# Windowed attention's row maxima applied on VectorE and through the bias of ScalarE's exponentials, and the weights of the tile before turned between two projections

## The chip, the cores and the metric

The kernel runs on one core of a Trainium2 chip. The metric is the device time of one execution in microseconds; lower is better. One execution of the kernel before was also profiled, and all rows below are of that execution.

## The reference

The reference is a two-layer model on x of shape (8, 512, 128). Layer 0 adds a retention branch and a six-deep transformer branch to x; layer 1 adds a softmax attention and a ternary MLP. All of the change lies in the transformer branch, which is about three quarters of the time:

```python
for i in range(6):                       # DEPTH
    x = attn_layer(shift_tokens(x), Wqkv[i], q_scale[i], k_scale[i], Wo[i]) + x
    x = ffn_layer(shift_tokens(x), ...) + x
# attn_layer: q, k, v = x @ Wqkv (3 x 1024), 16 heads of 64; q, k l2-normalized, scaled, rotated
# local_attention, window 32, each window looks at itself and at the one before it:
sim = einsum('bhwie,bhwje->bhwij', bq, bk2) * 8.0
sim = where(mask, -max, sim); attn = softmax(sim, -1)     # 64 columns per row
out = einsum('bhwij,bhwje->bhwie', attn, bv2)             # then @ Wo
```

## The kernel before, in words

`transformer_stage` writes out one program for each engine by hand. The unit of work is a tile of 128 tokens: 4 tiles a sequence (TPS), 8 sequences (SEQS), 6 layers, so 192 tiles, and one period t for each of them. In period t every engine works on several tiles at once: the scores and the softmax of tile t, the projections of tile t + 2, the turning of q and k and the projection of v of tile t + 1, the weighing of the values of tile t - 1, the turning of the result of tile t - 2. Work of a whole sequence comes once in four periods. In this text the periods are named by t modulo 4: **P0**, the gate period (the MLP's hidden layer, `job(t, 4)`), **P1** (the MLP's output, `job(t, 5)`, and an output projection), **P2** (the mean, `job(t, 2)`), **P3** (the variance and an output projection). The order on each engine is the order of the calls in its loop over t; nothing reorders it, and the engines are tied by counting semaphores.

The softmax of a tile of 128 query rows and 16 heads by 64 keys stands in two PSUM banks, PS[0] and PS[1] (even and odd heads, 8 heads by 64 columns each). Before the change a row's maximum is handled by TensorE:

- `score` (L1490, L1497) puts mask and q.k into PS; it waits for the exponentials of the tile before (`exp_done`).
- `maximum` (VectorE, L1694) writes the 16 negated maxima of each row to `nmx`.
- `turn_max` (TensorE, L1507) turns nmx into a PSUM bank, `copy_max` (ScalarE, L1812) copies it to `mt`, and `shift` (TensorE, two matmuls, L1515) spreads it back over PS with a constant 0/1 matrix `pick` and so subtracts it.
- `exponentials` (ScalarE, one instruction of 1024 columns, L1819) writes `pw`; `weights_across` (TensorE, 8 transposes, L1525) turns pw in the same period, `copy_weights` (L1826) copies it to `pt`, `sum_weights` (VectorE, L1700 and L1702) gives the reciprocal row sums.

Around them stand `project` (L1455: three matmuls for each 512 columns of q or k), `square` (ScalarE, L1800), `rotate` (VectorE, L1674 and L1677), `sum_squares` (L1685), `turn_result` (L1550) with `copy_result` (L1833) and `low_result` (L1718), `weigh` (L1541) with `normalize` (L1710), `turn_qk` (L1558) with `copy_qk` (L1844), `project_v` (L1455) with `copy_v` (L1806), `hidden` (L1590), `mlp_output` (L1597) with `final` (L1750), `mean` (L1576), `variance` (L1581), `output` (L1569).

All turned results, and those of hidden, mlp_output, mean, variance and output, go through two banks, PT[0] and PT[1], in strict turn: the list `turns` fixes the sequence, and `emptied` makes TensorE wait until the occupant two turns back was read. `project(t+2, 2)` and `(t+2, 3)` wait for rotations 0 and 1 of that tile (the same PK banks), `project_v(t+1, 0)` and `(t+1, 1)` for rotations 2 and 3.

Of the kernel before, what the change touches and what calls it, by code (L numbers as in the profile page):

```python
# [22 lines left out]
CH = 512  # L23
# [1051 lines left out]
def transformer_stage(nc, ps, sem, w, xa, ones, eps, ident, first):  # L1075
# [6 lines left out]
    with ExitStack() as c:  # L1082
# [21 lines left out]
        pick = sb("pick", [32, 2, PAIRS], F32R)  # L1104
# [13 lines left out]
        nmx = sb("nmx", [128, 128])  # L1118
        mt = sb("mt", [32, TILE], F32R)
# [18 lines left out]
        pick_ready = sem("tr_pick_ready")  # L1138
# [24 lines left out]
        mt_ready = sem("tr_mt_ready")  # L1163
# [30 lines left out]
        CONST_LOADS = 16 * 4  # L1194
# [12 lines left out]

        def layer_of(n):
            return n // (SEQS * TPS)

        turns, use = [], {}
        for t in range(FIRST_PERIOD, PERIODS):
            if is_tile(t):
                turns.append(("max", t))
            if is_tile(t - 2):
                turns += [("on", t - 2, 0), ("on", t - 2, 1)]
            if job(t, 5) is not None:
                turns.append(("out", job(t, 5)))
            if is_tile(t):
                turns += [("pt", t, 0), ("pt", t, 1)]  # L1220
# [12 lines left out]
            if half(t) is not None:  # L1233
                turns.append(("wo", half(t)))
# [3 lines left out]
        def emptied(pe, turn):  # L1238
# [16 lines left out]
            elif what == "max":  # L1255
                pe.wait_ge(mt_ready, m + 1)
# [20 lines left out]
        with nc.Block() as block:  # L1277

            @block.sync
            def _(sp):  # L1280
# [63 lines left out]
                sp.dma_start(hb[0:32, 0, 0:2 * PAIRS], w["c_pick"]).then_inc(const_loaded, 16)  # L1344
# [20 lines left out]
            def _(pool):  # L1365
# [60 lines left out]
                for t in range(FIRST_PERIOD, PERIODS):  # L1426
                    if job(t, 4) is not None:
                        layer_norm(job(t, 4))
                    if is_tile(t + 1):
                        refine(t + 1)  # L1430
                        scale(t + 1, 0)
                        scale(t + 1, 1)
# [17 lines left out]
            def _(pe):  # L1450
# [52 lines left out]

                def turn_max(n):
                    emptied(pe, ("max", n))
                    pe.wait_ge(max_done, 2 * n + 2)
                    nc.tensor.transpose(bank(("max", n))[:, 0:128], nmx[:, :], ident[:, :]).then_inc(turn_done, 1)  # L1507

                def shift(n):

                    pe.wait_ge(mt_ready, n + 1)
                    if n == 0:
                        pe.wait_ge(pick_ready, 1)
                    for e in range(2):
                        last = nc.tensor.matmul(PS[e], mt[:, :],  # L1515
                                                pick[:, e, :].unsqueeze(2).broadcast_to([32, PAIRS, 2 * WIN]), start=False, stop=True,
                                                skip_group_check=True)
                    last.then_inc(shift_done, 1)
# [83 lines left out]
                for t in range(FIRST_PERIOD, PERIODS):  # L1602
                    if is_tile(t):
                        score(t)
                    if is_tile(t + 2):
                        project(t + 2, 0)
                        project(t + 2, 1)
                    if is_tile(t):
                        turn_max(t)
# [3 lines left out]
                    if is_tile(t):  # L1613
                        shift(t)
# [5 lines left out]
                    if is_tile(t - 1):  # L1620
                        weigh(t - 1)
                    if is_tile(t):
                        weights_across(t, 0)
                        weights_across(t, 1)
                    if is_tile(t + 1):
                        turn_qk(t + 1, 0)
                        turn_qk(t + 1, 1)
                    if job(t, 4) is not None:
# [19 lines left out]
            def _(dve):  # L1648
# [40 lines left out]
                def maximum(n):  # L1689
                    dve.wait_ge(score_done, n + 1)  # L1690
                    if n:
                        dve.wait_ge(turn_done, use[("max", n - 1)] + 1)
# [4 lines left out]

                def sum_weights(n):
                    dve.wait_ge(exp_done, n + 1)
                    nc.vector.tensor_reduce(rs[:, :, :], pw[:, :, :, :], AX.X, ALU.add).then_inc(rsum_done, 1)  # L1700
# [53 lines left out]
                nc.vector.memset(xf[64:128, 0:1], 0.0)  # L1754
                nc.vector.memset(nmx[:, :], 0.0).then_inc(zeroed, 1)
                dve.wait_ge(zeroed, 2)
                for t in range(FIRST_PERIOD, PERIODS):
# [7 lines left out]
                    if is_tile(t - 2):  # L1765
                        low_result(t - 2, 0)
                        low_result(t - 2, 1)
                    if is_tile(t + 2):
                        sum_squares(t + 2, 0)
                        rotate(t + 2, 2)  # L1770
                        rotate(t + 2, 3)
                    if job(t, 5) is not None:
                        final(job(t, 5))
# [9 lines left out]
                    if is_tile(t):  # L1783
                        sum_weights(t)
# [10 lines left out]
            def _(act):  # L1795
# [12 lines left out]
                def copy_max(n):  # L1808
                    act.wait_ge(turn_done, use[("max", n)] + 1)
                    if n:  # L1810
                        act.wait_ge(shift_done, n)
                    nc.scalar.activation(mt[:, :], bank(("max", n))[0:32, 0:TILE], ACT.Copy).then_inc(mt_ready, 1)  # L1812

                def exponentials(n):
# [92 lines left out]
                nc.scalar.activation(pick[:, :, :].rearrange("p e h -> p (e h)"), hb[0:32, 0, 0:2 * PAIRS],  # L1907
                                     ACT.Copy).then_inc(pick_ready, 1)
                nc.scalar.preload_act_table_set("natural_log_exp_and_others")
                for t in range(FIRST_PERIOD, PERIODS):  # L1910
                    if job(t, 3) is not None:
                        square_x(job(t, 3))
                    if is_tile(t + 2):
                        square(t + 2, 0)
                        square(t + 2, 1)
                    if is_tile(t):
                        copy_max(t)
# [3 lines left out]
                    if is_tile(t):  # L1921
                        exponentials(t)
# [3 lines left out]
                    if is_tile(t):  # L1926
                        copy_weights(t, 0)
                        copy_weights(t, 1)
                    if job(t, 4) is not None:
                        affine(job(t, 4))  # L1930
                    if is_tile(t + 1):
                        copy_qk(t + 1, 0)
                        copy_qk(t + 1, 1)
                    if job(t, 4) is not None:
                        gelu(job(t, 4), 0)
                    if is_tile(t + 1):
                        copy_v(t + 1, 0)
                        copy_qk(t + 1, 2)
                        copy_qk(t + 1, 3)
                    if job(t, 4) is not None:  # L1940
# [357 lines left out]
def constants():  # L2298
# [21 lines left out]
    p = np.zeros((32, 2, PAIRS), f)  # L2320
    for e in range(2):
        for hp in range(PAIRS):
            p[e * PAIRS + hp, e, hp] = 1.0
    t["c_pick"] = p.reshape(32, 2 * PAIRS)

# [97 lines left out]
```

## Time and profile before

| | us |
|---|---|
| three runs | 4444.76, 4459.14, 4467.17; median 4459.14 |
| the profiled execution | 4453.36 |
| its span (first to last instruction) | 4451.3 |
| first score to last score (192 tiles) | 236.7 to 3662.8 |
| TensorE busy | 3982.7 (89%) |
| VectorE busy | 3161.9 (71%) |
| ScalarE busy | 2691.3 (60%) |
| GpSimd busy | 2434.7 (55%) |

The span leaves out about 2 us around the program. The scores stretch over 3426 us, so a period is 17.94 us on average; four periods, P0 to P3, make a batch. Busy times are sums over an engine's instructions; whether one of them bounds a period is read from what the others wait for.

### The profile page before, as it was taken

How to read it: one execution, taken by the hardware profiler on the slowest of the kernel's cores; microseconds unless marked ns; L12 is line 12 of the kernel's file. 1: busy time of each engine (PE TensorE's matmuls, PEld its weight loads, DVE VectorE, ACT ScalarE, POOL GpSimd, SP SyncE). 2: the span in 40 equal slices, each digit the busy share in tenths (PEclk: the TensorE clock that was granted, in tenths of full speed). 3: DMA queues.
4: the chain of work that ended last, by engine and by line, in shares of the span. 5: the costliest groups of instructions: out<-in, count | busy, mean ns of one | idle time of the engine just before them, and what ended most of it. 6: DMA issues, size and time to landing. Idle time of an engine off the chain costs nothing. (4 is left out here: it accounts for less than half of the span.)

```text
span 4451.3 us, 161745 instructions
## 1 busy us (share of the span) xinstructions
PE 3982.7 (89%) x69962; PEld 2703.1 (61%) x70154; DVE 3161.9 (71%) x4790; ACT 2691.3 (60%) x4870; POOL 2434.7 (55%) x2168
## 2 busy tenths in 40 slices
PE   7789999999999999999999999999999994588887
PEld 5567666666766676666667666766666662122223
DVE  5577777777777777777777777777777765477755
ACT  5456666666666666666666666666666653266655
POOL 3476566666666666666666666666665651211105
PEclk9899999999999999999999999999999997599978
DMA  1123222232223322223222232322222220211100
GB/s 45 35 72 82 65 64 65 70 90 67 68 61 77 79 74 65 64 70 84 70 67 69 66 87 62 76 60 73 68 66 65 66 70 29 36 30 25 27 9 24
DMA packets 163974, 271.58 MB, mean 61 GB/s; under 512 B 40260, under 2 KB 49476, under 8 KB 162244
## 3 DMA queue, kind: packets, MB, share of 16 engines
q1 hardware_dynamic: 163272, 261.26, 23.8%
q8 instruction: 558, 9.14, 0.9%
q14 instruction: 144, 1.18, 0.1%
HBM read 23.84 MB, written 4.19 MB: 6 GB/s over the span
## 5 line engine op out<-in xcount | busy, mean ns | idle before, releaser
L1390 POOL TENSOR_TENSOR tr_qm<-tr_qm,tr_qn 128x1024 f32<-128x1024 f32 x384 | 910.6, 2378 | 377.8 <-DVE tr_qn L1677 375.8
L1800 ACT ACTIVATE tr_sqr<-ps 128x512 f32<-128x512 f32 x768 | 458.1, 597 | 603.2 <-PE ps L1455 570.5
L1384 POOL TENSOR_TENSOR tr_qm<-tr_qm,tr_rn 128x1024 f32<-128x1024 f32 x384 | 723.4, 1906 | 15.1
L1455 PE MATMUL ps<-tr_whi,tr_xhi 128*128 128x512 f32 x1152 | 559.9, 486 | 27.6 <-POOL tr_xlo L1399 14.6
L1674 DVE TENSOR_TENSOR tr_qm<-ps,tr_rope 128x512 f32<-128x512 f32 x768 | 524.3, 683 | 40.0 <-ACT tr_sqr L1800 33.7
L1677 DVE TENSOR_TENSOR tr_qn<-ps,tr_rope 128x512 f32<-128x512 f32 x768 | 522.0, 680 | 0.0
L1558 PE MATMUL ps<-ident,tr_qm 128*128 128x128 f32 x3072 | 432.5, 281 | 56.1 <-ACT tr_pt L1826 47.9
L1694 DVE TENSOR_REDUCE tr_nmx<-ps 128x8 f32<-128x512 f32 x384 | 247.4, 686 | 325.7 <-PE ps L1497 325.7
L1826 ACT ACTIVATE tr_pt<-ps 128x512 f32<-128x512 f32 x384 | 209.4, 595 | 428.8 <-PE ps L1525 428.8
L1685 DVE TENSOR_REDUCE tr_ss<-tr_sqr 128x16 f32<-128x1024 f32 x384 | 463.6, 1207 | 0.0
L1455 PE MATMUL ps<-tr_wlo,tr_xhi 128*128 128x512 f32 x1152 | 459.6, 399 | 0.3 <-issue 0.3
L1455 PE MATMUL ps<-tr_whi,tr_xlo 128*128 128x512 f32 x1152 | 456.7, 396 | 0.4 <-issue 0.4
L992 DVE TENSOR_REDUCE sm_nmax<-ps 128x1 f32<-128x512 f32 x512 | 320.5, 683 | 176.2 <-PE ps L916 176.2
L1558 PEld LDWEIGHTS ps<-ident,tr_qm 128*128 128x128 f32 x3072 | 340.5, 141 | 155.0 <-ACT tr_pt L1826 93.1
L1049 ACT ACTIVATE sm_pt<-ps 128x512 f32<-128x512 f32 x512 | 275.9, 599 | 173.3 <-PE ps L927 173.0
L1497 PEld LDWEIGHTS ps<-tr_kt,tr_qt 64*32 64x32 f32 x24576 | 275.6, 105 | 122.0 <-issue 118.8
L1497 PE MATMUL ps<-tr_kt,tr_qt 64*32 64x64 f32 x24576 | 316.1, 225 | 31.8 <-issue 31.5
L1541 PEld LDWEIGHTS ps<-tr_v,tr_pt 64*32 64x32 f32 x24576 | 261.7, 106 | 114.3 <-issue 113.9
L1590 PE MATMUL ps<-tr_xc,tr_w 128*128 128x512 f32 (+1 forms) x576 | 282.1, 613 | 39.4 <-ACT tr_kt L1844 28.5
L1541 PE MATMUL ps<-tr_v,tr_pt 64*32 64x64 f32 x24576 | 296.3, 227 | 22.1 <-issue 22.1
L1455 PEld LDWEIGHTS ps<-tr_whi,tr_xhi 128*128 128x128 f32 x1152 | 218.2, 189 | 154.7 <-issue 112.2
L1806 ACT ACTIVATE tr_tv<-ps 128x512 f32<-128x512 f32 x384 | 229.6, 598 | 72.1 <-PE ps L1455 57.6
(242 smaller groups left out, 8162.2 us busy)
## 6 DMA issues: line engine op xcount, KB each, us to landing
tr_v<-tr_tv SPq DMA_DIRECT2D x1152, 128.0 KB
tr_v<-tr_tv SPq DMA_DIRECT2D x672, 64.0 KB
tr_wraw<-in_tr_wqkv SPq DMA_DIRECT2D x6, 1536.0 KB
tr_xs<-xa SPq DMA_DIRECT2D x48, 128.0 KB, 2.5
tr_xf<-xa SPq DMA_DIRECT2D x48, 128.0 KB, 2.3
tr_xs<-xa SPq DMA_DIRECT2D x48, 127.8 KB, 3.0
tr_xf<-xa SPq DMA_DIRECT2D x48, 127.8 KB, 2.3
sm_qs<-sm_hi SPq DMA_DIRECT2D x64, 64.0 KB
```

The source lines that it names most:

```text
L992: nc.vector.tensor_reduce(nmax[:, q % 2, r * TPS + i:r * TPS + i + 1], PM[n % RING], AX.X, ALU.max, negate=True).then_inc(max_done, 1)
L1384: nc.gpsimd.tensor_tensor(x, x, rn[:, n % 2, i, :].unsqueeze(2).broadcast_to([128, HEADS, DH]), ALU.mult).then_inc(scaled, 1)
L1390: nc.gpsimd.tensor_tensor(x, x, qn[:, 2 * i:2 * i + 2, :], ALU.add).then_inc(add_done, 1)
L1455: last = nc.tensor.matmul(out, x[:, par, tokens], wt[:, col:col + CH], start=(k == 0), stop=(k == 2))
L1497: last = nc.tensor.matmul(PS[e][wi * WIN:(wi + 1) * WIN, hp * 2 * WIN:(hp + 1) * 2 * WIN], qt[r, hp, wi * WIN:(wi + 1) * WIN], kt[r, hp, t ...
L1541: last = nc.tensor.matmul(PV[f][wi * WIN:(wi + 1) * WIN, cols], pt[r, e, i, wi * WIN:(wi + 1) * WIN], v2[r, n % 2, wi, cols], start=True, ...
L1558: last = nc.tensor.transpose(bank(("qk", n, i))[:, a * 128:(a + 1) * 128], qm[:, n % 2, i, a * 128:(a + 1) * 128], ident[:, :])
L1590: nc.tensor.matmul(bank((kind, j, i))[0:HW[i], :], w1[:, at:at + HW[i]], xc[:, :], start=True, stop=True).then_inc(turn_done, 1)
L1674: nc.vector.tensor_tensor(heads(qm[:, n % 2, i, :]), heads(PK[i % 2]), cos.unsqueeze(1).broadcast_to([128, 8, DH]), ALU.mult)
L1677: nc.vector.tensor_tensor(qn[:, i, :].rearrange("p (h a d) -> p h a d", a=2, d=DH // 2), swapped, sin.rearrange("p (a d) -> p a d", a=2).u ...
L1685: nc.vector.tensor_reduce(ss[:, n % 2, i, :], sqr[:, 2 * i:2 * i + 2, :].rearrange("p a (h d) -> p (a h) d", d=DH), AX.X, ALU.add).then_in ...
L1800: nc.scalar.activation(sqr[:, i, :], PK[i % 2], ACT.Square).then_inc(sq_done, 1)
```

## The change

The maximum no longer goes through TensorE. `turn_max`, `copy_max`, the two matmuls of `shift`, the tiles `mt` and `pick` and a constant's load are gone. In their place:

- In gate periods (P0) VectorE adds nmx to both halves of PS and writes to pw (two tensor_tensor of 512 columns), and one ScalarE instruction takes the exponential of pw in place.
- In the other periods VectorE does this for the half of PS[0] alone; for PS[1] ScalarE runs 8 exponentials of 64 columns, one a head, with the head's column of nmx as bias and the row sum as accumulator output. They are put in three groups (5, 1 and 2) between other work of ScalarE.
- Row sums on VectorE are taken of the half (or, of a gate tile, of all) in the next period, and `weights_across` and `copy_weights` too are done for tile t - 1 in period t, on TensorE between the first and the second projection of the pair, where tile t stood before.
- `weigh` stands behind the first two `turn_qk` now; on VectorE sum_weights and shift come ahead of rotation 2, `final` between rotations 2 and 3, the first sum_squares behind rotation 3; on GpSimd layer_norm stands behind refine and the first scale.

```diff
         turns, use = [], {}
         for t in range(FIRST_PERIOD, PERIODS):
-            if is_tile(t):
-                turns.append(("max", t))
+            if is_tile(t - 1):
+                turns += [("pt", t - 1, 0), ("pt", t - 1, 1)]
             if is_tile(t - 2):
                 turns += [("on", t - 2, 0), ("on", t - 2, 1)]
             if job(t, 5) is not None:
                 turns.append(("out", job(t, 5)))
-            if is_tile(t):
-                turns += [("pt", t, 0), ("pt", t, 1)]
             if is_tile(t + 1):
                 turns += [("qk", t + 1, 0), ("qk", t + 1, 1)]
...
+                def shift(n):
+                    dve.wait_ge(max_done, 2 * n + 2)
+                    if n:
+                        dve.wait_ge(turn_done, use[("pt", n - 1, 1)] + 1)
+                        dve.wait_ge(rsum_done, n)
+                    for e in range(2 if shifted_all(n) else 1):
+                        last = nc.vector.tensor_tensor(
+                            pw[:, e, :, :], PS[e].rearrange("p (h j) -> p h j", j=2 * WIN),
+                            nmx[:, e * PAIRS:(e + 1) * PAIRS].unsqueeze(2).broadcast_to([128, PAIRS, 2 * WIN]), ALU.add)
+                    last.then_inc(shift_done, 1)
...
+                def exponentials_shifted(n):
                     act.wait_ge(shift_done, n + 1)
+                    halves = slice(0, 2 if shifted_all(n) else 1)
+                    both = pw[:, halves, :, :].rearrange("p e h j -> p (e h j)")
+                    last = nc.scalar.activation(both, both, ACT.Exp)
+                    if shifted_all(n):
+                        last.then_inc(exp_done, 1)
+
+                def exponentials(n, heads):
                     if n:
                         act.wait_ge(turn_done, use[("pt", n - 1, 1)] + 1)
-                        act.wait_ge(rsum_done, n)
-                    nc.scalar.activation(pw[:, :, :, :].rearrange("p e h j -> p (e h j)"), ps[:, 0:2 * CH],
-                                         ACT.Exp).then_inc(exp_done, 1)
+                        act.wait_ge(rr_ready, n)
+                    act.wait_ge(max_done, 2 * n + 2)
+                    for h in heads:
+                        last = nc.scalar.activation(pw[:, 1, h, :], PS[1][:, h * 2 * WIN:(h + 1) * 2 * WIN], ACT.Exp,
+                                                    bias=nmx[:, PAIRS + h:PAIRS + h + 1],
+                                                    accum_out=rs[:, 1, h:h + 1])
+                    if h == PAIRS - 1:
+                        last.then_inc(exp_done, 1)
```

TensorE in one P2, from the score to the mean. Rows read: line, operation, output<-input, shape, and how many in a row; `tr_nmx` are the maxima, `tr_on` the result, `tr_pw` the weights, `tr_qm` q and k, `tr_v` the values. Before:

```order
L1497 MATMUL ps<-tr_kt,tr_qt 32x64 x64
...
L1455 MATMUL ps<-tr_wlo,tr_xhi 128x512
L1507 MATMUL ps<-ident,tr_nmx 128x128
L1550 MATMUL ps<-ident,tr_on 128x128 x8
L1515 MATMUL ps<-tr_pick,tr_mt 128x512 x2
...
L1541 MATMUL ps<-tr_v,tr_pt 32x64 x64
L1525 MATMUL ps<-ident,tr_pw 128x128 x8
L1558 MATMUL ps<-ident,tr_qm 128x128 x8
```

The same stretch of the change:

```order
L1493 MATMUL ps<-tr_kt,tr_qt 32x64 x64
...
L1451 MATMUL ps<-tr_wlo,tr_xhi 128x512
L1505 MATMUL ps<-ident,tr_pw 128x128 x8
...
L1451 MATMUL ps<-tr_wlo,tr_xhi 128x512
L1530 MATMUL ps<-ident,tr_on 128x128 x8
...
L1538 MATMUL ps<-ident,tr_qm 128x128 x8
L1521 MATMUL ps<-tr_v,tr_pt 32x64 x64
```

Three matmuls are gone, the turning of the weights has moved up between projections 0 and 1, and weigh has moved behind the first turning of q and k.

ScalarE in one P2, before (`tr_sqr` are the squares, `tr_othi` the result's upper part, `tr_kt` and `tr_qt` the turned keys and queries, `tr_tv` the values):

```order
L1800 ACTIVATE tr_sqr<-ps 128x512 x2
L1812 ACTIVATE tr_mt<-ps 32x128
L1833 ACTIVATE tr_othi<-ps 128x4x128 x2
L1819 ACTIVATE tr_pw<-ps 128x1024
L1800 ACTIVATE tr_sqr<-ps 128x512 x2
L1826 ACTIVATE tr_pt<-ps 128x512 x2
L1844 ACTIVATE tr_kt<-ps 128x4x128 x2
L1806 ACTIVATE tr_tv<-ps 128x512
L1844 ACTIVATE tr_qt<-ps 128x512 x2
```

ScalarE in the same period of the change:

```order
L1794 ACTIVATE tr_sqr<-ps 128x512
L1826 ACTIVATE tr_pt<-ps 128x512 x2
L1794 ACTIVATE tr_sqr<-ps 128x512
L1833 ACTIVATE tr_othi<-ps 128x4x128 x2
L1794 ACTIVATE tr_sqr<-ps 128x512 x2
L1806 ACTIVATE tr_pw<-tr_pw 128x512
L1844 ACTIVATE tr_kt<-ps 128x4x128 x2
L1816 ACTIVATE tr_pw,tr_rs<-ps,tr_nmx 128x64 x5
L1800 ACTIVATE tr_tv<-ps 128x512
L1816 ACTIVATE tr_pw,tr_rs<-ps,tr_nmx 128x64
L1844 ACTIVATE tr_qt<-ps 128x512 x2
L1816 ACTIVATE tr_pw,tr_rs<-ps,tr_nmx 128x64 x2
```

The copies of the weights now part squares 0 and 1, and eight small exponentials stand among the copies of keys, values and queries.

VectorE in one P1 of the change, from the maxima on (`tr_rs` are the row sums, `xa` the residual stream):

```order
L1669 TENSOR_REDUCE tr_nmx<-ps 128x8 x2
...
L1709 TENSOR_TENSOR tr_otlo<-ps,tr_othi 128x4x128 x2
L1691 TENSOR_REDUCE tr_rs<-tr_pw 128x16
L1693 RECIPROCAL tr_rr<-tr_rs 128x16
L1681 TENSOR_TENSOR tr_pw<-ps,tr_nmx 128x512
L1651 TENSOR_TENSOR tr_qm<-ps,tr_rope 128x512
L1654 TENSOR_TENSOR tr_qn<-ps,tr_rope 128x512
L1741 SCALAR_TENSOR_TENSOR xa<-ps,tr_b,xa 128x512
```

Before, sum_squares stood between L1718 and rotation 2, the row sums at the period's end, and `final` behind rotation 3.

## Rows read from the trace of the kernel before

**Rows 1.** The page, part 1: busy time and share of the span.

```profile
PE 3982.7 (89%) x69962; PEld 2703.1 (61%) x70154; DVE 3161.9 (71%) x4790; ACT 2691.3 (60%) x4870; POOL 2434.7 (55%) x2168
```

**Rows 2.** P3, P0, P1, P2: length, then busy PE, PEld, DVE, ACT, POOL, clock.

```profile
1715.21:1732.54 17.33, 16.93 (x337) 13.34 (x337) 13.65 (x21) 11.40 (x22) 10.47 (x10) 1.00 0.40 97
1732.54:1752.51 19.97, 18.79 (x323) 11.92 (x323) 14.09 (x22) 13.21 (x22) 13.43 (x13) 1.00 0.13 32
1752.51:1771.54 19.03, 18.52 (x341) 14.04 (x341) 13.62 (x21) 11.31 (x22) 12.49 (x15) 1.00 0.26 65
1771.54:1785.75 14.21, 13.88 (x313) 10.21 (x313) 12.41 (x19) 9.26 (x18) 8.28 (x5) 1.00 0.35 86
```

**Rows 3.** Groups of TensorE: busy, mean ns, idle just before them.

```profile
L1541 PE MATMUL ps<-tr_v,tr_pt 64*32 64x64 f32 x24576 | 296.3, 227 | 22.1 <-issue 22.1
L1497 PE MATMUL ps<-tr_kt,tr_qt 64*32 64x64 f32 x24576 | 316.1, 225 | 31.8 <-issue 31.5
```

**Rows 4.** TensorE in that P2: start us, us, instruction.

```profile
1773.34 0.50 PE L1455 MATMUL ps<-tr_whi,tr_xhi 128*128 128x512 f32 x1
1774.14 0.39 PE L1455 MATMUL ps<-tr_whi,tr_xhi 128*128 128x512 f32 x1
1777.05 0.50 PE L1455 MATMUL ps<-tr_whi,tr_xhi 128*128 128x512 f32 x1
1780.06 1.09 PE L1525 MATMUL ps<-ident,tr_pw 128*128 128x128 f32 x8
1781.40 1.15 PE L1558 MATMUL ps<-ident,tr_qm 128*128 128x128 f32 x8 [0.25 <-ACT tr_pt L1826]
1782.30 0.48 PE L1455 MATMUL ps<-tr_whi,tr_xhi 128*128 128x512 f32 x1
1784.66 1.02 PE L1576 MATMUL ps<-tr_xf,ones 128*128 128x512 f32 x2
```

**Rows 5.** VectorE in the same P2.

```profile
1773.59 1.29 DVE L1694 TENSOR_REDUCE tr_nmx<-ps 128x8 f32<-128x512 f32 x2 [1.67 <-PE ps L1497]
1774.97 0.69 DVE L1674 TENSOR_TENSOR tr_qm<-ps,tr_rope 128x512 f32<-128x512 f32 x1
1777.37 1.28 DVE L1718 TENSOR_TENSOR tr_otlo<-ps,tr_othi 128x512 fp32r<-128x512 f32 x2
1784.41 1.21 DVE L1700 TENSOR_REDUCE tr_rs<-tr_pw 128x16 f32<-128x1024 f32 x1
1785.65 0.25 DVE L1702 RECIPROCAL tr_rr<-tr_rs 128x16 f32<-128x16 f32 x1
```

**Rows 6.** ScalarE in the same P2.

```profile
1774.34 1.30 ACT L1800 ACTIVATE tr_sqr<-ps 128x512 f32<-128x512 f32 x2 [4.74 <-PE ps L1455]
1777.15 1.03 ACT L1819 ACTIVATE tr_pw<-ps 128x1024 f32<-128x1024 f32 x1
1782.09 1.09 ACT L1844 ACTIVATE tr_kt<-ps 128x512 f32<-128x512 f32 x2 [0.25 <-PE ps L1558]
```

**Rows 7.** ScalarE in the first stage, 64, 1 and 16 columns with a pointer operand.

```profile
11.98 3.93 ACT L665 ACTIVATE ret_decay<-ret_lag,ret_lng 128x64 f32<-128x64 f32 x16
16.05 0.28 ACT L667 ACTIVATE ret_over<-ret_ahead,ret_lng 128x1 f32<-128x1 f32 x1
16.23 0.29 ACT L668 ACTIVATE ret_kdec<-ret_lng,ret_left 128x16 f32<-128x16 f32 x1
```

**Rows 8.** TensorE's output projection in P3; hidden layer and ScalarE's affine step in P0.

```profile
1729.04 0.69 PE L1569 MATMUL ps<-tr_othi,tr_wohi 128*128 128x256 f32 x1
1744.17 1.96 PE L1590 MATMUL ps<-tr_xc,tr_w 128*128 128x512 f32 x4 [0.62 <-ACT tr_kt L1844]
1742.72 0.81 ACT L1895 ACTIVATE tr_xc<-tr_xc,tr_lnb,tr_lng 128x512 f32<-128x512 f32 x1
```

**Rows 9.** TensorE in P1.

```profile
1759.74 2.74 PE L1597 MATMUL ps<-tr_hb,tr_w 128*128 128x512 f32 x6
1762.41 1.48 PE L1541 MATMUL ps<-tr_v,tr_pt 64*32 64x64 f32 x128
```

More of the change, by code:

```diff
@@ L1206, in half, with shifted_all @@
             return (t - 2) // 2 if is_tile(t - 2) and t % 2 == 1 else None
+        def shifted_all(n):
+            return job(n, 4) is not None
         def layer_of(n):
@@ L1426, in _ @@
                 for t in range(FIRST_PERIOD, PERIODS):
+                    if is_tile(t + 1):
+                        refine(t + 1)
+                        scale(t + 1, 0)
                     if job(t, 4) is not None:
@@ L1502, in score @@
                     last.then_inc(score_done, 1)
[L1504 to L1518, printed above, removed]
                 def weights_across(n, e):
@@ L1606, in _ @@
                         project(t + 2, 0)
+                    if is_tile(t - 1):
+                        weights_across(t - 1, 0)
+                        weights_across(t - 1, 1)
+                    if is_tile(t + 2):
                         project(t + 2, 1)
-                    if is_tile(t):
-                        turn_max(t)
                     if is_tile(t - 2):
@@ L1627, in _ @@
                         turn_qk(t + 1, 1)
+                    if is_tile(t - 1):
+                        weigh(t - 1)
                     if job(t, 4) is not None:
@@ L1767, in _ @@
                         low_result(t - 2, 1)
+                    if is_tile(t - 1):
+                        sum_weights(t - 1)
+                    if is_tile(t):
+                        shift(t)
+                    if is_tile(t + 2):
+                        rotate(t + 2, 2)
+                    if job(t, 5) is not None:
+                        final(job(t, 5))
+                    if is_tile(t + 2):
+                        rotate(t + 2, 3)
                     if is_tile(t + 2):
                         sum_squares(t + 2, 0)
[L1770 to L1773, printed above, removed]
                     if is_tile(t - 1):
@@ L1806, in copy_v @@
                     nc.scalar.activation(tv[:, n % 2, i * CH:(i + 1) * CH], PK[i], ACT.Copy).then_inc(v_read, 1)
[L1808 to L1814, printed above, removed]
[L1815 removed]
+                def exponentials_shifted(n):
+                    act.wait_ge(shift_done, n + 1)
+                    halves = slice(0, 2 if shifted_all(n) else 1)
+                    both = pw[:, halves, :, :].rearrange("p e h j -> p (e h j)")
[3 more added lines that the diff above has]
+                def exponentials(n, heads):
                     if n:
                         act.wait_ge(turn_done, use[("pt", n - 1, 1)] + 1)
[L1818 to L1820 removed]
+                        act.wait_ge(rr_ready, n)
[6 more added lines that the diff above has]
+                        last.then_inc(exp_done, 1)
                 def copy_weights(n, e):
@@ L1914, in _ @@
                         square(t + 2, 0)
+                    if is_tile(t - 1):
+                        copy_weights(t - 1, 0)
+                        copy_weights(t - 1, 1)
+                    if is_tile(t + 2):
                         square(t + 2, 1)
-                    if is_tile(t):
-                        copy_max(t)
                     if is_tile(t - 2):
@@ L1933, in _ @@
                         copy_qk(t + 1, 1)
+                    if is_tile(t) and not shifted_all(t):
+                        exponentials(t, range(0, 5))
                     if job(t, 4) is not None:
@@ L1937, in _ @@
                         copy_v(t + 1, 0)
+                    if is_tile(t) and not shifted_all(t):
+                        exponentials(t, range(5, 6))
+                    if is_tile(t + 1):
                         copy_qk(t + 1, 2)
                         copy_qk(t + 1, 3)
+                    if is_tile(t) and not shifted_all(t):
+                        exponentials(t, range(6, PAIRS))
                     if job(t, 4) is not None:
@@ L2318, in constants @@
     t["c_mask"] = np.ascontiguousarray(np.tile(m, (1, 1, PAIRS))).astype(bf)
[L2320 to L2324, printed above, removed]
     half = np.arange(0, DH, 2, dtype=f)
```

38 lines of the change are left out of this document (7 added, 31 removed).

## The prediction

> **What bounds the kernel now.** I read the share of busy time first [rows 1]: TensorE 89%, the others 71% and less. Then the four kinds of period one by one [rows 2]: a batch of P3, P0, P1, P2 takes 17.33 + 19.97 + 19.03 + 14.21 = 70.54 us at a granted clock of 1.00, and TensorE is busy for 94 to 98% of each. So before the change TensorE's own program is the bound; the others wait for it. 192 tiles from 236.7 to 3662.8 us make 71.8 us for four, 1.2 more than this clean batch: stops of one or two microseconds inside the long bursts of 64-column matmuls, 22.1 us of them in weigh and 31.5 us in the score over the kernel [rows 3].
>
> Then one P2 in order of time. Set S as the end of its score, 1773.34, 1.80 us into the period [rows 2, 4]. Projection 1 starts at S + 0.80, projection 2 at S + 3.71 [rows 4]; a projection takes 0.80 and 8 transposes 0.90, so 3.71 - 0.80 - 0.80 - 0.90 = 1.2 us of each period is the detour of the maxima through TensorE. VectorE runs on without a gap: maxima from S + 0.25, rotation 0 from S + 1.63, both rotations 2.40, low_result 1.2 [rows 5].
>
> **What the change takes away.** 1.2 us on TensorE in each of 192 periods, 230 us if TensorE stayed the bound, and on ScalarE the copy of the maxima and 1.03 us of exponentials [rows 6], one instruction of the 9.26 us that it is busy in a P2 [rows 2]; 0.53 and 8e come back. The moved weigh releases the value buffers later, but SP's transfers into them wait for copy_v at the period's end anyway, so their DMAs don't move. The row sums' half costs VectorE 0.68 instead of 1.21, and the shift costs 0.68 more: its load of 12.4 us in a P2 [rows 2] stays as it is. What changes is what waits for what: the shift now stands on VectorE ahead of rotations 2 and 3, for which both projections of v wait, and on ScalarE the exponentials stand ahead of copies that free TensorE's two turning banks.
>
> **The new chain in P2 and P3**, from S, by rows. Projection 0 to +0.80, 8 transposes to +1.65 (0.85, a little under the 0.90 that followed a wait [rows 4]), projection 1 to +2.44; ScalarE starts 0.2 after a projection's last matmul is issued (1774.14 to 1774.34 [rows 4, 6]), so square 1 ends at +3.24 (0.60, two of 512 columns being 0.50 apart [rows 6]); rotation 1, which stood at +2.83, starts at +3.27 and ends at +4.47; low_result to +5.67; half a row sum and the reciprocal (0.68 + 0.25 [rows 5]) to +6.6; shift to +7.28; its exponential of 512 columns (0.53, half of the 1.03 [rows 6]) to +7.85; two copies of keys, 0.50 each [rows 6], to +8.85. Then five small exponentials of e each, copy_v (0.50), one more, two copies of queries (1.0), two more, and 0.15 until the score may start: **+10.5 + 8e**. The mean and the variance want the bank of the first copy of queries: **+10.0 + 6e**. TensorE itself is done sooner: it waits once for rotation 1 (about 0.4), once for rotation 2 (about 0.8), and has project_v 1 behind it at +11.
>
> **The price e** isn't in the trace: no instruction of the kernel before has an accumulator output. From below: sixteen 128x64 instructions with a pointer operand take 3.93, so 0.24 each [rows 7]. From above: 0.24 plus an instruction of its own that writes one column; the one of 128x1 takes 0.18 until the next starts (16.05 to 16.23 [rows 7]): 0.42. I take 0.30, nearer to the row of the same shape. The range keeps 0.24 and 0.42.
>
> On e the Trainium skill speaks against the change. "ScalarE: Activation LUTs", section "What ACT_TABLE_LOAD costs", puts an ACTIVATE at 186 ns + 0.833 a column + 93 for a pointer, with 93 of overlap: 0.24 for 64 columns, and the trace agrees (0.24). "VectorE: DVE Perf Modes", section "Two Vector instructions with no wait between them", says that an instruction with an accumulator output is two, the second a read of the accumulator. If that holds on ScalarE, a one-column second instruction by the first page's figures adds 0.09, an estimate of 0.33 for e, and the sum below would end near 4512.
>
> **The sum per batch**, against the clean one:
> - P2: with e = 0.30 the next score starts at 1.80 + 12.9 = 14.70, against 14.21: +0.49. (By the mean: 1.80 + 11.8 + 1.09 = 14.69, the same.)
> - P3: the output projection started at 13.83 and ran 3.50 to the end [rows 2, 8]. Its bank now comes with the second copy of queries, at S + 10.5 + 6e = 14.10; + 3.50 = 17.60, against 17.33: +0.27.
> - P0: no small exponentials. The hidden layer waits for the copy of keys, as it does now at 11.63 into the period [rows 2, 8]. Two shifts end at S + 7.88; 1024 exponentials (0.93) to +8.85, the affine step (0.81 less 0.10 of overlap [rows 8]) to +9.56, the copy to +10.16: hidden at 12.0. What follows is as before: +0.40.
> - P1 (S is 2.03): mlp_output takes 2.67 [rows 9]. `final` stands behind the full row sum (1.24, a gate tile [rows 5]), shift and rotation 2: S + 5.67 + 1.24 + 0.2 + 0.6 + 1.2 = S + 8.9, plus 0.74 and 0.06: the second turn_qk can't start before 11.75, as its bank holds the MLP's output. TensorE reaches it at S + 8.5, so it stops for 1.2. From there, 9.13 (1762.41 to 1771.54) less the weights' 1.34 [rows 2, 4, 9] less half a turn_qk (0.45) = 7.34: 19.1, against 19.03: +0.10.
> - Sum +1.26; 48 batches: +60.
> - Weigh now comes ahead of the wait for rotation 2, so its stops fall into waiting time: -22 [rows 3]. The score's 31.5 stay, as the chain begins with it.
>
> +38 on the profiled execution's 4453.4 (span 4451.3 and 2 around it) gives 4492. The median of three runs lies 6 above that execution, so I say 4495. GpSimd's new order I cost at nothing: it is busy for 13.4 of P0's 20 us [rows 2], and the affine step that waits for its layer_norm starts only behind the shift and the exponentials, at about S + 8.9, later than now. If that cover were gone, the hidden layer and P0 would slip one for one.
>
> **The rivals.**
> - Faster. The exponentials read PSUM, and e is 0.20: the copy of the maxima did 128 columns of PSUM in 0.25. P2 is then 14.07 (-0.14), P3 17.0 (-0.33), the batch +0.03; with the hidden stops -21 us, and if the score's stops went too, because TensorE now has waits in which to catch up on them, -52: **4401**. Below e = 0.24 it decides. For it: the same stretch has idle time that it lacked. Against: P0 and P1 don't depend on e and lose 24 us. Were my waits unreal and TensorE the bound, 4453 - 230 + 0 = 4223 would be the end; rotation 1, final and the copies speak against this. Chance 0.20.
> - No change: e between 0.24 and 0.27. At 0.24 P2 is 14.31, P3 17.24, the batch +0.5: +2 us with the hidden stops, **4460**. Chance 0.25.
> - Much slower: the accumulator comes out by an instruction laid end to end, e = 0.42. P2 15.66, P3 18.32, and in P1 the output projection too waits for its bank: 14.05 + 6e + 3.1 = 19.67. The batch +3.5, less the stops +145: **4600**. Chance 0.15.
> - The forecast, e from 0.27 to 0.36, 4480 to 4545. Chance 0.40.
>
> **Range and chances.** Faster than 4437 only in the first case: 0.20. Within 0.5% (about what a measurement of this kernel can tell from no change, 4437 to 4481): 0.25, the second case. Slower: 0.55, the other two. Range 4425 to 4590: it takes in half of the fast case and most of the slow one.
>
> **What the profile after would show.** TensorE's busy share down to about 85%. New idle of TensorE of 0.3 to 0.5 before projection 3 and 0.7 to 0.9 before project_v, released by VectorE's rotation; 1.2 in P1 before the second turn_qk, released by `final`; before the mean, the variance or the score, released by ScalarE. Small exponentials about 0.3 apart. P2 about 14.7, P3 17.6, P0 20.4, P1 19.1. The forecast is wrong if the small exponentials run at 0.25 or below, if they run above 0.4, or if rotation 1 doesn't wait for square 1.

## The result, and the profile after

| | before | changed |
|---|---|---|
| median of the runs | 4463.16 | 4554.41 |
| lowest and highest | 4444.76 to 4467.27 | 4530.61 to 4561.41 |
| ratio (95% interval) | | 1.0223 (1.0199 to 1.0247) |
| span of the profiled execution | 4451.3 | 4555.5 |

The change makes the kernel slower, by 2.2% or some 99 us as the ratio has it, by 91 us as the two medians have it. The forecast was slower by 0.8%, 4495, with a range that reached 4590: the right side, but less than half of the size.

The page after, part 1:

```profile
PE 3832.3 (84%) x69386; PEld 2651.7 (58%) x69578; DVE 3237.8 (71%) x5027; ACT 2886.5 (63%) x7013; POOL 2435.1 (53%) x2168
```

Beside [rows 1] TensorE lost 150 us of busy time and the span grew by 104: it waits now. Four periods, P0, P1, P2 and P3, read as [rows 2] (length, busy PE, PEld, DVE, ACT, POOL, granted clock). A stop is an idle stretch of TensorE for which the profile shows nothing that it waits for; these four have none:

```profile
1704.39:1724.80 20.41, 17.46 (x319) 11.67 (x320) 14.78 (x23) 12.84 (x21) 13.50 (x11) 1.00 0.14 37
1724.81:1743.70 18.89, 17.37 (x337) 13.36 (x338) 14.23 (x21) 13.07 (x37) 11.88 (x14) 1.00 0.25 62
1079.06:1093.77 14.71, 12.85 (x309) 9.75 (x310) 12.60 (x20) 10.06 (x31) 8.53 (x5) 1.00 0.35 87
1093.77:1111.21 17.44, 15.88 (x333) 12.84 (x334) 13.76 (x23) 13.03 (x39) 10.74 (x13) 1.00 0.37 90
```

They are 20.41, 18.89, 14.71 and 17.44, where the forecast had 20.4, 19.1, 14.7 and 17.6. This P1 is among the shortest of its kind, the middle half of which take 19.2 to 19.65; the other three are typical of periods without a stop. So a clean batch is near its forecast. But many P0 are not like this one:

```profile
1777.25:1799.30 22.05, 18.89 (x319) 12.34 (x320) 14.78 (x23) 12.73 (x21) 13.46 (x11) 0.92 0.14 35
1791.00:1792.00 1.00, 1.00 (x4) 0.48 (x2) 0.60 (x2) 0.69 (x1) 0.72 (x1) 0.50 0.00 0
```

The same work takes 1.6 us more, and in the microsecond of the second line TensorE has a granted clock of 0.50, the lower level of 1.2 GHz. The hidden layer of the two P0, from TensorE in order of time (start, duration, and the idle ahead in brackets), the good one first:

```profile
1716.48 1.96 PE L1570 MATMUL ps<-tr_xc,tr_w 128*128 128x512 f32 x4 [2.32 <-ACT tr_kt L1844]
...
1789.31 3.45 PE L1570 MATMUL ps<-tr_xc,tr_w 128*128 128x512 f32 x4 [2.32 <-ACT tr_kt L1844]
1791.78 1.41 PE L1451 MATMUL ps<-tr_whi,tr_xhi 128*128 128x512 f32 x1
```

Both waited 2.32 us for the copy of the keys, where it had been 0.62 [rows 8]; the second soon fell to the lower clock, and its same four matmuls took 3.45 us. In that trace 27 of the 46 gate periods have a low clock there and a median of 21.98; the 19 others have 20.40. Before the change no P0 had it.

From the starts of all scores in the two traces, the mean of each kind of period (t of 8 and later) and of the batch:

| | P0 | P1 | P2 | P3 | batch |
|---|---|---|---|---|---|
| before | 20.22 | 19.08 | 14.99 | 17.83 | 72.1 |
| changed | 21.31 | 19.69 | 15.09 | 18.11 | 74.2 |

48 times the difference of 2.1 is 100 us, the whole loss. Half of it is in P0.

The four runs of the changed kernel say the same without a trace: the one of 4530.61 had a mean granted clock of 0.955, the other three, of 4551 to 4561, had 0.947 or 0.948. One program, two counts of low periods, some 25 us.

The low clock is not new with the change. Before it, seven P2 and one P3 had it, in or behind idle stretches of 1.2 to 1.7 us, as this one that waited 1.24 us for VectorE (instruction, then the granted clock behind it):

```profile
768.96 0.47 PE L1455 MATMUL ps<-tr_whi,tr_xhi 128*128 128x512 f32 x1 [1.24 <-DVE tr_qn L1677]
...
770.50:773.50 3.00, 3.00 (x131) 2.15 (x129) 3.00 (x6) 0.64 (x2) 3.00 (x2) 0.50 0.02 5
```

The changed kernel has eight such periods as well, besides its 27 P0.

The waits of P2 are where they were forecast, 0.52 ahead of projection 3 (forecast 0.3 to 0.5) and 0.50 ahead of project_v (forecast 0.7 to 0.9). TensorE (projection 3, project_v 0, the mean) and ScalarE's small exponentials:

```profile
1085.55 0.47 PE L1451 MATMUL ps<-tr_whi,tr_xhi 128*128 128x512 f32 x1 [0.52 <-DVE tr_qn L1654]
...
1089.27 0.50 PE L1451 MATMUL ps<-tr_whi,tr_xhi 128*128 128x512 f32 x1 [0.50 <-DVE tr_qn L1654]
...
1092.46 1.12 PE L1556 MATMUL ps<-tr_xf,ones 128*128 128x512 f32 x2 [0.65 <-ACT tr_qt L1844]
```

```profile
1089.55 0.32 ACT L1816 ACTIVATE tr_pw<-ps,tr_nmx 128x64 f32<-128x64 f32 x1
1089.74 0.21 ACT L1816 ACTIVATION_READ_ACCUMULATOR tr_pw<-ps,tr_nmx 128x1 f32 x1
1089.84 0.33 ACT L1816 ACTIVATE tr_pw<-ps,tr_nmx 128x64 f32<-128x64 f32 x1
```

The accumulator output is an instruction of its own. From one exponential to the next are 0.29 us (1089.55 to 1089.84): 0.19 until the read, 0.10 for it. The sum had 0.30. That is what "VectorE: DVE Perf Modes" of the Trainium skill, section "Two Vector instructions with no wait between them", says of VectorE's accumulator output, and the trace shows it on ScalarE; the estimate of 0.33 from the skill's figures was a little high.

What did not come as forecast besides the clock are weigh's stops. Weigh in TensorE's groups, as in [rows 3]:

```profile
L1521 PE MATMUL ps<-tr_v,tr_pt 64*32 64x64 f32 x24576 | 295.7, 226 | 53.7 <-issue 53.7
```

The idle inside weigh rose from 22.1 to 53.7 us: from 3.5 to 10.2 in P0, from none to 11.9 in P1, from 17.6 to 22.7 in P2, from 1.1 to 8.9 in P3. What it costs depends on what comes next. In P2 the waits that come later, for rotation 2 and for the copy of queries, take most of it in: at a full clock a P2 with a stop of 1.4 to 1.6 us in weigh takes 14.9 to 15.4, against 14.7, where before such a P2 took 15.8 to 16.4, against 14.2. In P0 the wait for the keys takes it in. In P1 weigh stands behind the wait for `final`, and nothing is left to take it in: the P1 with such a stop take 20.9 and more.

```profile
1736.12 0.66 PE L1538 MATMUL ps<-ident,tr_qm 128*128 128x128 f32 x4 [1.03 <-DVE xa L1741]
```

### The profile page after: what moved, and what is told of

The parts are those of the page before. It is cut to its first block and busy times, and to the rows that moved or that the text cites. A ratio compares the mean times of both kernels' runs of the same rounds, so it can differ in the third digit from the quotient of the medians.

```text
span 4555.5 us, 163023 instructions
## 1 busy us (share of the span) xinstructions
PE 3832.3 (84%) x69386; PEld 2651.7 (58%) x69578; DVE 3237.8 (71%) x5027; ACT 2886.5 (63%) x7013; POOL 2435.1 (53%) x2168
## 5 line engine op out<-in xcount | busy, mean ns | idle before, releaser
L1451 PE MATMUL ps<-tr_whi,tr_xhi 128*128 128x512 f32 x1152 | 609.1, 529 | 158.5 <-DVE tr_qn L1654 139.1
L1538 PEld LDWEIGHTS ps<-ident,tr_qm 128*128 128x128 f32 x3072 | 368.0, 144 | 155.4 <-DVE xa L1741 58.8
L1570 PE MATMUL ps<-tr_xc,tr_w 128*128 128x512 f32 (+1 forms) x576 | 308.6, 662 | 112.8 <-ACT tr_kt L1844 95.5
L1816 ACT ACTIVATE tr_pw<-ps,tr_nmx 128x64 f32<-128x64 f32 x1168 | 364.4, 339 | 0.0
L1521 PE MATMUL ps<-tr_v,tr_pt 64*32 64x64 f32 x24576 | 295.7, 226 | 53.7 <-issue 53.7
L1800 ACT ACTIVATE tr_tv<-ps 128x512 f32<-128x512 f32 x384 | 241.3, 628 | 131.4 <-PE ps L1451 130.7
```

The source lines that it names most:

```text
L1451: last = nc.tensor.matmul(out, x[:, par, tokens], wt[:, col:col + CH], start=(k == 0), stop=(k == 2))
L1521: last = nc.tensor.matmul(PV[f][wi * WIN:(wi + 1) * WIN, cols], pt[r, e, i, wi * WIN:(wi + 1) * WIN], v2[r, n % 2, wi, cols], start=True, ...
L1538: last = nc.tensor.transpose(bank(("qk", n, i))[:, a * 128:(a + 1) * 128], qm[:, n % 2, i, a * 128:(a + 1) * 128], ident[:, :])
L1816: last = nc.scalar.activation(pw[:, 1, h, :], PS[1][:, h * 2 * WIN:(h + 1) * 2 * WIN], ACT.Exp, bias=nmx[:, PAIRS + h:PAIRS + h + 1], accu ...
```

## The experiments

Differences to the changed kernel are differences of the two ratios to the kernel before, times 4459; their uncertainty is some 14 us. Periods are medians over each trace, and "low" counts the P0 of 46 in which the granted clock fell.

| | median us | ratio (95%) | P0 | P1 | P2 | P3 | low |
|---|---|---|---|---|---|---|---|
| before | | 1 | 20.14 | 19.01 | 14.21 | 17.65 | 0 |
| changed | 4554.41 | 1.0223 (1.0199 to 1.0247) | 21.81 | 19.38 | 14.71 | 17.91 | 27 |
| e1_busy_wait | 4523.30 | 1.0148 (1.0126 to 1.0170) | 20.43 | 19.35 | 14.72 | 17.47 | 0 |
| e2_gate_copies_first | 4516.52 | 1.0137 (1.0112 to 1.0162) | 20.02 | 19.35 | 14.78 | 18.03 | 17 |
| e3_weigh_before_turning | 4528.12 | 1.0156 (1.0133 to 1.0179) | 21.19 | 19.24 | 14.70 | 18.09 | 23 |
| e4_no_accumulator | 4501.86 | 1.0093 (1.0069 to 1.0118) | 21.22 | 19.25 | 14.16 | 17.60 | 23 |
| e5_reordered | 4381.15 | 0.9861 (0.9844 to 0.9877) | 18.82 | 19.24 | 14.03 | 17.82 | 1 |
| e6_copies_first_short | 4496.73 | 1.0116 (1.0099 to 1.0132) | 21.90 | 19.37 | 13.99 | 17.80 | 26 |
| e7_all_shifted | 4619.40 | 1.0399 (1.0381 to 1.0416) | 22.47 | 19.76 | 14.78 | 18.00 | 30 |
| e8_weights_behind | 4487.80 | 1.0112 (1.0087 to 1.0138) | 20.22 | 19.11 | 14.47 | 17.81 | 19 |
| e9_reordered_behind | 4340.02 | 0.9760 (0.9744 to 0.9776) | 18.57 | 19.13 | 13.71 | 17.57 | 0 |

About half of the P3 hold a stop or another delay of 0.3 us or more, so a median can hide what an edit does to a period that has none. The lower quartiles show it:

| | P0 | P1 | P2 | P3 |
|---|---|---|---|---|
| before | 19.99 | 18.98 | 14.19 | 17.14 |
| changed | 20.41 | 19.21 | 14.68 | 17.44 |
| e4_no_accumulator | 20.32 | 19.11 | 14.12 | 17.05 |
| e5_reordered | 18.71 | 19.22 | 13.95 | 16.68 |
| e6_copies_first_short | 20.43 | 19.19 | 13.94 | 16.68 |
| e7_all_shifted | 21.02 | 19.63 | 14.76 | 17.60 |
| e8_weights_behind | 20.18 | 18.96 | 14.45 | 17.20 |
| e9_reordered_behind | 18.45 | 19.10 | 13.69 | 16.44 |

**Is it the clock?** TensorE gets something to do in P0's wait:

```diff
                     if is_tile(t - 1):
                         weigh(t - 1)
+                    if shifted_all(t) and is_tile(t):
+                        pe.wait_ge(shift_done, t + 1)
+                        for _ in range(8):
+                            nc.tensor.matmul(PS[0], identb[:, :], mask[:, 1, :], start=True, stop=True,
+                                             skip_group_check=True)
```

> The changed kernel, with 8 matmuls of 512 bf16 columns into a score bank that nobody reads any more, put behind weigh in P0, where TensorE waits 2.3 us for the copied keys; they are extra work and their result is not used. Clock theory (the idle of 2.3 us in P0 drops TensorE's granted clock to 0.5, which costs 1.6 us in 27 of 46 gate periods): the low clock behind the wait is gone, every P0 takes 20.4 to 20.6, and the time falls by 27 x 1.6 = 43 us, to about 4510. Rival (the excess of P0 is ScalarE's or VectorE's, or a stop in the instruction stream): P0 stays at 22 in more than half of the batches and the time at 4554 or above.

Measured: 33 us less than the changed kernel, with 368 matmuls more. Of 46 gate periods none had the low clock, and their mean fell from 21.31 to 20.59. TensorE in one of them:

```profile
1480.82 1.90 PE L1608 MATMUL ps<-tr_mask,tr_identb 128*128 128x512 bf16 x8
1483.18 1.95 PE L1570 MATMUL ps<-tr_xc,tr_w 128*128 128x512 f32 x4 [0.46 <-ACT tr_kt L1849]
```

The hidden layer still waits for the keys and starts no sooner, but its four matmuls take 1.95, as in the good P0. So the clock is what makes the long P0 long, shown by adding work. The gain is under the 43 expected because the 8 matmuls also use up the waiting time that had taken in weigh's stops: the six P0 of e1 with a stop in weigh take 21.3 to 22.0, where in the changed kernel such a P0 with a full clock took 20.4. Besides, the count of low P0 differs from execution to execution.

**What holds the hidden layer back, and what stands behind it?** ScalarE's order in P0:

```diff
-                    if is_tile(t):
+                    if is_tile(t) and not shifted_all(t):
                         exponentials_shifted(t)
                     if job(t, 4) is not None:
                         affine(job(t, 4))
                     if is_tile(t + 1):
                         copy_qk(t + 1, 0)
                         copy_qk(t + 1, 1)
+                    if is_tile(t) and shifted_all(t):
+                        exponentials_shifted(t)
```

> The changed kernel, but in P0 ScalarE does the affine step and the two copies of keys ahead of the exponentials, in the 1.6 us in which it now waits for VectorE's shift. If ScalarE's order behind the shift is what holds the hidden layer back, hidden starts when weigh ends, at 9.8 instead of 12.06 into the period, no wait is left that could drop the clock, the first gelu follows the table load at about 12.1 instead of 13.8, and P0 takes about 18.7 instead of 20.4 or 22.0: 46 x 1.7 + 43 = 121 us less, about 4433. Rival (P0 is bound behind the hidden layer, by gelu and gated): P0 loses only the low clock, 4510.

Measured: 38 us less, not 121. The hidden layer does start at 9.9 in most P0, when weigh ends, yet P0 ends at 20.0, only 0.4 sooner:

```profile
1706.47 0.66 PE L1538 MATMUL ps<-ident,tr_qm 128*128 128x128 f32 x4 [1.63 <-DVE tr_hb L1735]
```

The second turning of queries waits 1.63 for `gated`, whose gelu was done in time, but which stands on VectorE behind sum_squares and normalize:

```profile
1703.35 1.21 DVE L1662 TENSOR_REDUCE tr_ss<-tr_sqr 128x16 f32<-128x1024 f32 x1
1704.48 1.28 DVE L1701 TENSOR_TENSOR tr_on<-ps,tr_rr 128x512 f32<-128x512 f32 x2
1705.67 0.74 DVE L1735 SCALAR_TENSOR_TENSOR tr_hb<-ps,tr_b,tr_hb 128x512 f32<-128x512 f32 x1
```

My expectation missed this queue: the wait moved from ScalarE to VectorE, and with 1.63 us of it 17 gate periods still had the low clock, 16 of them now behind that wait and one behind a stop in weigh.

**What does P1's wait for `final` cost?** In P1 weigh goes ahead of the turning:

```diff
+                    if is_tile(t - 1) and job(t, 5) is not None:
+                        weigh(t - 1)
                     if is_tile(t + 1):
                         turn_qk(t + 1, 0)
                         turn_qk(t + 1, 1)
-                    if is_tile(t - 1):
+                    if is_tile(t - 1) and job(t, 5) is None:
                         weigh(t - 1)
```

> The changed kernel, but in P1 weigh stands ahead of turn_qk 0 and 1, as before the change, and so fills the wait for final (1.3 us of TensorE's idle). If that wait is what P1 costs: P1 falls by 1.3 us, 60 us in all, 4494. Rival, which I hold likelier: the second turn_qk still ends at about 12.2, and ScalarE's chain behind it (copy of keys, five exponentials, copy_v, one exponential, copy of queries) frees the bank of the output projection at about 15.9, against a start of 16.19 now: only 0.3 us of P1 is gained, 15 us in all, 4540.

Measured: 30 us less; P1's median fell by only 0.14 us and its mean by 0.37. So the wait for `final`, 1.03 us in most P1, was not P1's price: it comes back as a wait of the output projection for ScalarE's copy of queries, 1.2 us a period:

```profile
1741.21 0.39 PE L1549 MATMUL ps<-tr_othi,tr_wohi 128*128 128x256 f32 x1 [1.19 <-ACT tr_qt L1846]
```

The mean fell by more because weigh's idle fell from 53.7 to 41.8 us, and all of that in P1, where none was left: 0.26 a period. Of the 0.61 that P1 had lost in the mean, 0.26 are thus stops that came with weigh's new place, 0.24 stayed, and 0.11 is the rest of what e3 gave back.

**Do the small exponentials bound P2 and P3?**

```diff
                         last = nc.scalar.activation(pw[:, 1, h, :], PS[1][:, h * 2 * WIN:(h + 1) * 2 * WIN], ACT.Exp,
-                                                    bias=nmx[:, PAIRS + h:PAIRS + h + 1],
-                                                    accum_out=rs[:, 1, h:h + 1])
+                                                    bias=nmx[:, PAIRS + h:PAIRS + h + 1])
```

> The changed kernel with the accumulator output of the small exponentials left out: the row sums of the odd heads are not computed (ones stand in their place). An exponential then takes 0.20 instead of 0.29 until the next. If ScalarE's chain bounds P2 and P3, P2 falls from 14.7 by 8 x 0.09 = 0.7 and P3 from 17.44 by 6 x 0.09 = 0.5, 58 us in all, 4496. Rival (VectorE or TensorE bounds them): no change, 4554.

Measured: 58 us less, as expected, but not by the split expected: by the lower quartiles P2 fell by 0.56 (expected 0.7), P3 by 0.39 (expected 0.5) and P1, which has small exponentials too, by 0.10. Two exponentials now take 0.54 together with nothing between, so 0.20 from one to the next:

```profile
1499.95 0.54 ACT L1817 ACTIVATE tr_pw<-ps,tr_nmx 128x64 f32<-128x64 f32 x2
```

ScalarE's chain bounded both periods, and the accumulator reads are 0.09 each of it. It does so only for the first 0.56 of the 0.72 taken out in P2: TensorE's wait for the copy of queries ahead of the mean fell from 0.44 to 0.07 us on average, and its waits for VectorE's rotations, 1.0 us a P2, stayed.

**The same chain from its front.** In P2 and P3 the copies of keys go ahead of `exponentials_shifted`, with the edit of the second experiment under the condition `t % 4 >= 2`.

> The changed kernel, but in P2 and P3 ScalarE copies the keys in the time in which it now waits for the shift (0.9 us), ahead of the exponential of the shifted half; P0 and P1 are as in the changed kernel. If ScalarE's chain to the copy of queries and to the last exponential bounds both periods: the five exponentials start 0.95 earlier, P2 goes from 14.7 to 13.8 and P3 from 17.44 to 16.8, 46 x 1.5 = 70 us less, 4485. Rival (TensorE's wait for rotation 2 and VectorE's chain bound them already): under 0.2 in each, 4540.

Measured: 48 us less. P2 went to 13.99, 0.72 of the 0.9 expected. P3's median went only from 17.91 to 17.80, but a P3 without a delay went from 17.44 to 16.68, more than the 16.8 expected; 30 of the 45 P3 lie half a microsecond or more above that, where 22 of the changed kernel's did. So ScalarE's chain bounds both periods from this end too, and in P3 stops and other delays, which nothing takes in any more, give much of the gain back; the mean fell by 0.34.

**Was the sharing right?** All tiles are shifted on VectorE (`shifted_all` returns True).

> The changed kernel, but every tile is shifted on VectorE as in gate periods: no small exponentials, one of 1024 columns. VectorE does 0.6 of shift and 0.55 of row sums more ahead of rotation 2, ScalarE 8 x 0.29 less. If the sharing was right: project_v waits 1.2 longer in P2 and P3 (P2 14.9, P3 17.7), final comes 0.6 later in P1 (19.8), the full row sum 0.55 later in P0: about 1.7 a batch, 80 us slower than the changed kernel, 4635. Rival (the small exponentials with their accumulator reads are what costs): P2 and P3 fall by 0.6 or more, 4500.

Measured: 78 us slower than the changed kernel, as expected, and mostly by the steps that were expected: P1 19.76, P0 0.6 longer at a full clock and with 30 low clocks in place of 27. P2 and P3 rose by 0.08 and 0.16 by the lower quartiles, less than the 0.2 and 0.26 expected: there the two ways cost nearly the same. The sharing pays in P1 and P0, where VectorE's longer work holds up `final` (TensorE waits 1.63 for it in place of 1.03) and the shift (2.86 for the keys in place of 2.32).

**Was the turning between the two projections right?**

```diff
                     if is_tile(t + 2):
                         project(t + 2, 0)
+                        project(t + 2, 1)
                     if is_tile(t - 1):
                         weights_across(t - 1, 0)
                         weights_across(t - 1, 1)
-                    if is_tile(t + 2):
-                        project(t + 2, 1)
```

with `square(t + 2, 1)` ahead of the copies of the weights on ScalarE.

> The changed kernel, but the turning of the last tile's weights stands behind both projections of k (and its copies behind square 1), so the second part of the change is undone. Rotation 1 no longer waits 0.3 to 0.4 us for square 1, but the turning of the result waits for the copies of the weights, so the copies of the result come later and low_result waits for them: the chain gains 0.17 us a period, 30 us in all, 4525. Rival (turning between the projections pays): the wait moves to the turning of the result and projection 2, P2 and P3 lose 0.3 or more, 4570 or above.

Measured: 49 us less. By the lower quartiles each kind of period fell by 0.23 to 0.25 us, some 45 us over 192 periods. P0's median fell by 1.6 only because fewer than half of its periods (19) had the low clock in this execution. The turning of the result does wait 0.3 us for the copies of the weights, as the rival has it, but TensorE's waits for VectorE's rotations fall by more (in P2 from 1.0 to 0.5 us). The second part of the change is a loss by itself; the first part without it, which is e8, is still 1.1% slower than the kernel before.

**A version that is faster than both.** Three moves: ScalarE's copies of keys first in P0, P2 and P3; weigh ahead of the turning in P1; the first gated ahead of normalize:

```diff
                         sum_squares(t + 2, 0)
+                    if job(t, 4) is not None:
+                        gated(job(t, 4), 0)
                     if is_tile(t - 1):
                         normalize(t - 1, 0)
                         normalize(t - 1, 1)
-                    if job(t, 4) is not None:
-                        gated(job(t, 4), 0)
```

> The changed kernel with three moves. ScalarE's copies of keys (and in P0 the affine step) stand ahead of the exponentials of the shifted half in P0, P2 and P3; the first gated stands ahead of normalize on VectorE; weigh stands ahead of the first turn_qk in P1. By the last traces: P0's hidden layer starts at 9.9 and its second turning of queries no longer waits for gated (1.6 us), so P0 is 18.8 without a wait long enough for the low clock; P2 13.8 and P3 16.7 as in the run of the copies alone; P1 19.2. Four periods 68.5 against 71.8 with the changed order: 4554 - 48 x 3.3 - 40 of clock = 4355; stops in the instruction stream may leave it at 4390. That would be faster than the kernel before. Rival (other waits take over in P2 and P3): P0 alone gains, 4440 to 4460, no faster than before.

Measured 4381.15, 1.4% faster than before. P0 is 18.82, as expected, with one low clock in 46. By the lower quartiles P2 and P3 are 13.95 and 16.68, expected 13.8 and 16.7; P3's median is 17.82, as over half of the P3 hold a stop or another delay. With the weights turned behind both projections as well:

> The kernel with the three moves (4381) and, besides, the turning of the last tile's weights behind both projections, as in the run before it. If the two gains are independent: 0.1 to 0.2 us in each period, 30 us, 4350. Rival (with the copies of keys ahead, ScalarE is no longer late and rotation 1's wait for square 1 costs nothing, while the turning of the result now waits for the copies of the weights): no gain, 4380 or slower.

Measured 4340.02, ratio 0.9760 (0.9744 to 0.9776): 2.4% faster than before. The step from e5 is 45 us, that from the changed kernel to e8 was 49: within the uncertainty the two gains add up. Its P0 and P2:

```profile
1403.39:1421.97 18.58, 17.51 (x322) 11.65 (x321) 14.72 (x23) 12.68 (x20) 13.65 (x11) 1.00 0.16 43
1441.11:1454.80 13.69, 12.95 (x312) 9.81 (x310) 11.64 (x20) 9.96 (x31) 8.63 (x5) 1.00 0.67 163
```

Against [rows 2] P0 has gained 1.4 us and P2 0.5. Would the kernel before have gained as much by reordering alone? That was not run, but in its P0 and P2 TensorE was busy for 18.79 and 13.88 us [rows 2], longer than these whole periods. So the detour that the change removed is worth something once the new waits are filled.

## Why the prediction was right or wrong

- **TensorE as the bound before, 1.2 us a period taken away**: right in kind. 150 us of busy time are gone in place of 230, and 195 in e9; matmuls at the low clock, which count as busy for twice as long, make up some 43 of the difference between the two.
- **The chain through VectorE and ScalarE in P2 and P3, +10.5 + 8e**: right. A P2 without a stop takes 14.71, forecast 14.70; P3 17.44, forecast 17.60. The P3 that was read before, 17.33, was 0.2 longer than most without a delay (17.14), so the step is +0.30 against +0.27. e4 and e6 move the chain from both ends, and e4 runs at the fast rival's price, e = 0.20: it has P2 at 14.12 and P3 at 17.05, where that rival had 14.07 and 17.0.
- **The price e**: right, 0.29 against 0.30.
- **P0, "What follows is as before: +0.40"**: this is the step that failed. The forecast priced the hidden layer's later start (12.06, forecast 12.0) and not what the wait does to TensorE. Weigh had moved ahead of it, so the wait was 2.32 us where it had been 0.62 [rows 8], and behind it the granted clock was 0.50 in 27 of 46 gate periods. Each cost 1.6 us, 43 us in the profiled execution; e1, in which no P0 is low, took 33 back by work alone. The list of what the profile would show has no wait ahead of the hidden layer either. I had read the clock as 1.00 in four periods before [rows 2] and carried it over to a program with new waits, though eight other periods of that trace show 0.50 behind idle stretches of 1.2 to 1.7 us.
- **"-22 [rows 3]", weigh's stops fall into waiting time**: half right. In P2, where most of them were, they did: its mean rose by 0.1 where a P2 without a stop rose by 0.5, worth some 19 us. But weigh's idle grew to 53.7, and in P1 nothing takes it in. P1 came to +0.61 in the mean against +0.10.
- **P1's wait for `final`**: it is there (1.03 us in most, forecast 1.2), but it adds only 0.1 to 0.2 to P1: with the wait filled (e3) the output projection waits 1.2 for ScalarE's copy of queries instead. The forecast named one of two chains that end nearly together.
- **The sum**: +38 forecast. By the means of the two profiled executions P0 is 0.69 a period above its term (the clock, less the stops that the wait took in), P1 0.51, and P2 and P3 together 0.08 above theirs with the 22 us of stops counted: 33, 24 and 4 us, which make it 99. (4492 and the 6 of the median make 4498, where the text says 4495; nothing hangs on it.)

None of the rivals named the clock. The much slower case (+145) had the right size for a wrong reason: it rested on e = 0.42.

What stays open is why the stops inside weigh grew and moved. Those in P1 came and went with the place of weigh (e3); those in P0, P2 and P3 are there in every run with the change. What a stop is, no run here tells. It is open too what a low P0 has that a high one has not, as both waited 2.32 us.

## What to carry to other kernels

When TensorE gets a long wait that it did not have, ask two things: how long the wait is, and what clock comes behind it. Look for the low clock in the whole trace before, not only in the periods that are read closely. Taking work off the bounding engine can leave it waiting on a chain whose links stand in other engines' queues; the copies that free its banks belong in the others' idle time, ahead of work that waits for something late. A wait that is filled from one side (e2) comes back from the next queue unless that queue's order is moved with it (e5). And where stops fall at random, compare the periods that have none as well as the medians: a wait that is filled no longer takes the stops in.

## What the runs showed of the hardware

- TensorE's granted clock had two values here, 1.00 and 0.50, and the longer the wait of a TensorE that was busy on both sides, the more often 0.50 came behind it: in none of 46 periods behind P1's wait of 1.03 us in the changed kernel, in 16 of 46 gate periods behind 1.63 us (e2), in 19 with a wait of 2.22 (e8), in 23 to 27 with one of 2.32 (the changed kernel, e3, e4, e6), in 30 with one of 2.86 (e7). The count changed with the execution, and 8 matmuls put into the wait removed the low clock in all 46. "TensorE: Matmul & The Clock Gate" of the Trainium skill, in "Part 1: The HAM clock gate (the "warmup" mystery)", describes a gate that sets TensorE's clock by how busy the engine has been; the trace agrees, with 1.00 and 0.50 as its two values.
- On ScalarE an accumulator output is a second instruction. With it the exponential of 128x64 from PSUM with a pointer bias takes 0.29 from one to the next, without it 0.20, less than the 0.24 of the same shape from SBUF with a pointer operand [rows 7].
